# A four-layer graph network on one core: weighted in-degrees of the last layer summed in the first layer's edge stage, as three bf16 columns behind the pair counts

**Trace summary.** How to read it: one execution, slowest core, us unless ns; L and a number is a source line. 1 busy time by engine, 2 the same in 40 slices (tenths; PEclk the granted TensorE clock), 3 DMA queues, 4 the chain that set the end, 5 groups by cost and what they waited for, 6 DMA issues and landing times.

```text
span 1746.6 us, 18435 instructions
## 1 busy us (share of the span) xinstructions
PE 1499.2 (86%) x6007; PEld 917.9 (53%) x6008; DVE 858.3 (49%) x1813; ACT 580.3 (33%) x1236; POOL 435.4 (25%) x354
## 2 busy tenths in 40 slices
PE   6999772788899998869999988689776999998999
PEld 3455441756676675435555554355345644874444
DVE  2477665563122113256777644775677123661442
ACT  1155441511111111266777742443171201421000
POOL 1478771010000000552554100233000002840100
PEclk9999996678999999989999999799886999998999
DMA  9887676102767433762555101223001345530122
GB/s 329 318 272 233 211 240 253 59 30 86 235 217 255 143 111 115 184 135 60 103 109 114 31 1 61 73 72 108 0 5 33 121 168 192 157 85 24 49 72 91
DMA packets 117802, 225.06 MB, mean 129 GB/s; under 512 B 13392, under 2 KB 56016, under 8 KB 116960
## 3 DMA queue, kind: packets, MB, share of 16 engines
q1 hardware_dynamic: 78192, 117.03, 19.8%
q0 software_dynamic: 29952, 88.30, 18.5%
q10 hardware_dynamic: 9584, 18.79, 3.1%
HBM read 205.79 MB, written 18.28 MB: 128 GB/s over the span
## 4 chain that ended last, share of the span: by engine, by line
PE 62%; DVE 17%; issue 9%; DMA 5%; ACT 4%; POOL 3%; SPq 0%; DVEq 0%; POOLq 0%; ACTq 0%
PE bank L1743 21%; PE bank L1995 8%; PE bank L2293 5%; PE bank L2249 4%; PE bank L2008 4%; PE bank L1901 3%; PE bank L1795 2%; PE bank L2029 2%; DMA edge_rows<-edge_destination_rows,dstc 1%; DVE work L1387 1%; DVE stats L1029 1%; DVE edge_rows L1083 1%; DVE edge_rows L1081 1%; PE bank L1892 1%; PE bank L1843 1%
## 5 line engine op out<-in xcount | busy, mean ns | idle before, releaser
L600 POOL TENSOR_TENSOR rstd<-varp,half 128x1 f32<-128x1 f32 x36 | 29.0, 805 | 816.6 <-DVE varp L1031 816.6
L1743 PE MATMUL bank<-wring,hold 128*128 128x512 f32 x384 | 175.3, 604 | 14.7 <-DVE hold L1357 14.7
L1743 PE MATMUL bank<-wring,xT 128*128 128x512 f32 x288 | 129.6, 609 | 7.1 <-DMA wring<-in_L_gnn_Ww 3.7
L1743 PEld LDWEIGHTS bank<-wring,hold 128*128 128x128 f32 x384 | 72.9, 193 | 96.8 <-issue 74.9
L1302 DVE SCALAR_TENSOR_TENSOR big<-bank,b1e,big 128x128 f32<-128x128 f32 (+1 forms) x64 | 24.5, 383 | 155.1 <-ACT big L791 155.1
L742 ACT ACTIVATE leak<-bank 128x512 f32<-128x512 f32 x96 | 52.1, 595 | 136.3 <-PE bank L1892 136.3
L1743 PEld LDWEIGHTS bank<-wring,xT 128*128 128x128 f32 x288 | 55.9, 195 | 77.6 <-issue 73.6
L1901 PE MATMUL bank<-leak,wsel 128*8 128x256 f32 x384 | 88.8, 385 | 0.4 <-DVE logit L1099 0.4
L2293 PE MATMUL bank<-wring,xT 128*128 128x512 f32 x192 | 87.5, 602 | 0.0
L644 POOL DMA_INDIRECT ring<-message_destination_rows,dstc x48 | 82.0, 1708 | 16.2 <-issue 14.3
L637 POOL DMA_INDIRECT ring<-message_source_rows,srcc x48 | 51.8, 1079 | 123.0 <-PE bank L2068 94.3
(11 more groups left out here) (336 smaller groups left out, 3242.1 us busy)
## 6 DMA issues: line engine op xcount, KB each, us to landing
wring<-in_L_ffn_W SPq DMA_DIRECT2D x64, 512.0 KB, 4.7
more<-in_L_ffn_W SPq DMA_DIRECT2D x48, 512.0 KB, 5.6
wring<-in_L_ffn_experts SPq DMA_DIRECT2D x16, 512.0 KB, 4.4
wring<-in_L_gnn_W SPq DMA_DIRECT2D x12, 512.0 KB, 4.8
pair_logits<-leak ACTq DMA_DIRECT2D x3, 1536.0 KB, 12.0
pair_logits_odd<-leak ACTq DMA_DIRECT2D x3, 1536.0 KB, 14.3
big<-pair_logits SPq DMA_DIRECT2D x3, 1536.0 KB, 13.4
edge_rows<-pair_logits_odd SPq DMA_DIRECT2D x3, 1536.0 KB, 16.6
```

Source lines behind the costliest of these rows:

```text
L1743: last = pe.matmul(out, lhs(k), rhs(k), start=(k == 0), stop=(k == n - 1))
```

**Old kernel.**

| what | value |
|---|---|
| time, median of 3 (lowest to highest) | 1748.99 us (1744.02 to 1749.3) |
| the profiled execution: time, span | 1748.29 us, 1746.6 us |
| busy: PE, PEld, DVE, ACT, POOL | 1499.2, 917.9, 858.3, 580.3, 435.4 us |
| chain that ended last: PE, DVE, issue, DMA, ACT, POOL | 62%, 17%, 9%, 5%, 4%, 3% |
| share of that chain at L2249, the last layer's message sums | 4% |
| share of that chain at L1901, L1892, the first layer's edge stage | 3%, 1% |
| L1000, ScalarE's high part of a message tile, mean | 724 ns |

**Computes.**

```python
def _L3_gnn_ref(x, edge_index, edge_type, edge_weight, ...):
    src, dst = (edge_index[0], edge_index[1])
    xs = x[src]
    total_msg = jnp.zeros_like(xs)
    for r in range(NUM_REL):                      # 4
        w_r = jnp.where(edge_type == r, edge_weight, 0.0)
        total_msg = total_msg + (xs @ W_rel[r] + b_rel[r]) * w_r[:, None]
    agg = jax.ops.segment_sum(total_msg, dst, num_segments=n)
    deg = jax.ops.segment_sum(edge_weight, dst, num_segments=n)
    agg = agg / jnp.maximum(deg, 1.0)[:, None]
    h = x @ W_self + b_self + agg
    x1 = _layer_norm(x + h, ln1_g, ln1_b)
...
```

**Patch.** The degrees are now summed in the first layer. The edge weight is split into three bf16 parts at the kernel's start, by four small VectorE operations. In the first layer's edge stage each of the 144 counting matmuls is followed by one of three columns with the same weights, into columns 384 to 386 of the same bank; three small reductions keep the result in `degree`. In the last layer the 144 two-column matmuls, the matmul that zeroed their bank, the split of the edge weight and the reduction are gone, and the waits of the final update are now one for each block.

```diff
@@ VectorE, start of the kernel
             step(dve.scalar_tensor_tensor(pair[:, :], srcf[:, :], float(NODES), dstf[:, :], ALU.mult, ALU.add), pairs_r)
+            step(dve.tensor_copy(edge_weight[:, :, 0], ewc[:, :]))
+            step(dve.tensor_tensor(weight_left, ewc[:, :], edge_weight[:, :, 0], ALU.subtract))
+            step(dve.tensor_copy(edge_weight[:, :, 1], weight_left))
+            step(dve.tensor_tensor(edge_weight[:, :, 2], weight_left, edge_weight[:, :, 1], ALU.subtract), wdeg_r)
@@ VectorE, behind the first layer's edge stage
             for t in range(NT):
                 step(dve.tensor_copy(count[:, t, :], bank[5 + t][:, 0:NODES]))
+                step(dve.tensor_reduce(degree[:, t:t + 1], bank[5 + t][:, NODES:NODES + 3], AX.X, ALU.add))
@@ VectorE, last graph layer
-            step(dve.tensor_copy(wdeg[:, :, 0], ewc[:, :]))
-            step(dve.tensor_tensor(wdeg[:, :, 1], ewc[:, :], wdeg[:, :, 0], ALU.subtract), wdeg_r)
...
-            dve.wait_ge(agg_g, 2 * NT + 1)
-            step(dve.tensor_reduce(small1[:, 0, :], bank[3][:, 0:2 * NT].rearrange("p (t c) -> p t c", c=2), AX.X, ALU.add))
-            step(dve.tensor_scalar(small1[:, 0, :], small1[:, 0, :], 1.0, None, ALU.max))
+            step(dve.tensor_scalar(small1[:, 0, :], degree[:, :], 1.0, None, ALU.max))
             step(dve.reciprocal(small1[:, 0, :], small1[:, 0, :]))
             for t in range(NT):
+                dve.wait_ge(agg_g, NT + t + 1)
                 step(dve.scalar_tensor_tensor(y[:, t, :], bank[t][:, :], small1[:, 0, t:t + 1], y[:, t, :], ALU.mult, ALU.add))
@@ TensorE, first layer, count_pairs(e)
+                if e == 0:
+                    pe.wait_ge(wdeg_r, 1)
                 for t in range(NT):
-                    last = pe.matmul(bank[5 + t][:, 0:NODES], ebf[:, e % 4, 1, t * P:(t + 1) * P], ebf[:, e % 4, 0, :],
-                                     start=(e == 0), stop=(e == ET - 1), skip_group_check=True)
+                    ends = ebf[:, e % 4, 1, t * P:(t + 1) * P]
+                    pe.matmul(bank[5 + t][:, 0:NODES], ends, ebf[:, e % 4, 0, :],
+                              start=(e == 0), stop=(e == ET - 1), skip_group_check=True)
+                    last = pe.matmul(bank[5 + t][:, NODES:NODES + 3], ends, edge_weight[:, e, :],
+                                     start=False, stop=(e == ET - 1), skip_group_check=True)
                 last.then_inc(count_g, 1)
@@ TensorE, last graph layer
-            pe.wait_ge(wdeg_r, 1)
             pe.wait_ge(rel_r, 4 * NT)
-            pe.matmul(bank[3][:, 0:2 * NT], zeros[:, :], zeros[:, 0:2 * NT], start=True, stop=False, skip_group_check=True)
...
                         if (n, p) == (ET - 1, 1):
                             last.then_inc(agg_g, 1)
-                    last = pe.matmul(bank[3][:, 2 * t:2 * t + 2], lhs, wdeg[:, bass.ds(at + n, 1), :].rearrange("p a b -> p (a b)"),
-                                     start=False, stop=(n, t) == (ET - 1, NT - 1), skip_group_check=True)
-                last.then_inc(agg_g if n == ET - 1 else m_used, 1)
+                if n < ET - 1:
+                    last.then_inc(m_used, 1)
```

More of the change, by code:

```diff
@@ L173, in build @@
         crowd = sb("crowd", [P, EXPERTS], I32)
+        degree = sb("degree", [P, NT])
         with ExitStack() as third:
@@ L201, in build @@
             big = sb("big", [P, NT, NODES * HEADS], within=second)
-            wdeg = sb("wdeg", [P, ET, 2], F32R, within=second)
         with ExitStack() as second:
@@ L245, in build @@
         known = node_rows1[:, 0, :, :].rearrange("p t n -> p (t n)").rearrange("p (m n) -> p m n", m=KT)
+        edge_weight = work[:, 2, 3, 256:256 + 3 * ET // 2].bitcast(BF16).rearrange("p (e c) -> p e c", c=3)
+        weight_left = work[:, 2, 3, 384:384 + ET]
         qsum = sb("qsum", [P, 2, 12])
@@ L285, in build @@
         mask_r, pos_g = sem("mask_ready"), sem("position_product")
-        weighed, wdeg_r = map(sem, ("weighed_ready", "edge_weights_split"))
+        weighed, wdeg_r = map(sem, ("weighed_ready", "edge_weight_in_three_parts"))
         out_done = sem("out_written")
```

**Effect.** New time over old: 0.9924, so faster.

| | before | after |
|---|---|---|
| median of 5 runs | 1748.77 us | 1731.76 us |
| lowest to highest | 1743.96 to 1749.3 us | 1729.49 to 1740.16 us |
| profiled execution, time and span | 1748.29, 1746.6 us | 1740.16, 1738.4 us |

The ratio of the times is 0.9924 with a 95% interval of 0.9901 to 0.9947, so the change makes the kernel faster by about 13 us, and by 9 to 17 us within the interval; the medians lie 17 us apart. The profiled execution of the changed kernel is its longest of the five, so its stretches are compared one by one, not by its span.

The account below looks back on a forecast made before the run. It took GpSimd's gathers, 1.73 us a tile, as the last loop's next bound once TensorE lost a load: 1749.0 - 5 - 1.4 - 1 + 1 = 1742.5 us; predicted 1742.0 us, range 1732 to 1749.

Parts of the forecast that it names:

- TensorE has no gaps in the loop, its three loads fill it: Last graph layer's loop: 144 blocks in 84 us, 0.58 us each, filled by three weight loads of 188 ns (0.56 us).
- Two loads need at least 0.38 us a block, so TensorE could give back 0.15 to 0.2 us: Last layer's loop: with one load and matmul removed, TensorE alone could give back 21 to 28 us.
- The gathers come next at 1.43 + 0.30 us, so only 5 us are gained in the loop: Last layer's loop: GpSimd issues gathers back to back, 1.73 us a tile, so the loop ends near 1557.2, not 1562.1.
- the landing: End of the last layer's loop: last gather's issue ends at 1550.6, its data lands about 3.8 us later, at 1554.4.
- the gathers giving way: Last layer's loop: if gathers no longer hold at 1.73 us, TensorE sets the pace and the time is near 1730.
- The sum: Whole kernel: 1749.0 less 5 (loop), 1.4 (behind it) and 1 (faster gathers), plus 1 (first layer), given as 1742.5 us.
- the first layer's cost: First layer's edge stage: added loads and small matmuls nearly hidden in TensorE's wait; where not, about 1 us lost.
- the gathers' gain beside less busy engines: Last layer's loop: gathers may run a little faster beside a less busy TensorE and VectorE, 1 us more gained.
- 1.4 us behind the loop: After the last layer's loop: three small VectorE operations leave the chain and the first block's update starts earlier, 1.4 us gained.
- Six small matmuls cost 0.5 to 0.6 us a pair in the first layer, hidden in a wait of 0.68 us: First layer's edge stage: six added loads and small matmuls per pair of tiles nearly fit TensorE's wait for VectorE.

**Why the prediction was right on the direction and took the gain too small.**

The cause of the gain is the loop of the last graph layer, where TensorE was the limit before and after. A block is the sums of one tile of 128 edges for one third of the nodes. With three weight loads and matmuls it took 0.578 us, with two it takes 0.453: 0.125 us for each of the 143 blocks from the first to the last, 17.8 us, of which 2.3 us are lost again at the loop's start, where the first gathers set the pace. With 1.6 us from the end of the loop, and 0.2 us lost before its first matmul (15.5 + 1.6 - 0.2 by rounded numbers), the stretch from the first gather to the update fell from 91.1 to 74.3 us, 16.8 us. A kernel with only the last layer's part of the change had this gain (layer 133.1 us instead of 150.7, time ratio 0.9918), one with only the first layer's part had none (151.3 us, 1.0021 with an interval of 0.9998 to 1.0045). The whole change measured 0.9924 (0.9901 to 0.9947), 1731.76 us against 1748.77; 16.8 us would be 0.9904, inside that interval near its lower end.

- **"TensorE has no gaps in the loop, its three loads fill it": right.** Three loads of 188 ns are 0.564 of the 0.578 us. The matmul of two columns is far too short to cover the next load. Widened to 256 columns it left a block at 0.587 us, so its columns were not what it cost. That the load is, is read from the rows and was not tested apart.
- **"Two loads need at least 0.38 us a block, so TensorE could give back 0.15 to 0.2 us": too much.** The block went to 0.453 us: with two loads the matmuls of 512 columns, 0.227 us apart, take the time, and 188 ns of load hide behind each. The gain was 0.125 us. The bound used the loads alone and left the matmuls out. The kernel before already showed their pace: the same two matmuls of an earlier layer (L2082) start at 871.73, 871.96 and 872.19 us, 0.23 us apart.
- **"The gathers come next at 1.43 + 0.30 us, so only 5 us are gained in the loop": wrong, and the step that made the forecast too small.** The 1.43 us was the duration under this loop's rhythm, taken for a property of the gather. Each gather started 0.14 us after VectorE's operation for the low part of the message, which takes 0.75 us, and ended 0.82 us after it. The held gather and the gap of 0.30 us took 1.73 us, one tile of TensorE, so the next fell on the same spot. With that operation cut to 64 columns the gathers took 0.94 us, and the loop was no faster (91.7 us). In the changed kernel a gather takes 1.05 us, held a little by the one-hot operation, and with the gap 1.36 us, again one tile of TensorE; left alone it would take 0.95 + 0.30 = 1.25 us. The step also counted the landing, 3.8 us, from the end of the last gather's issue, where the profile counts it from the start: the data landed at 1552.9 us, not at 1554.4, so its own reasoning gives 6.4 us and not 5. The likeliest case was put at 1742 us for this reason, 10 us above the measured 1731.76. The median lies 0.24 us below the lower end of the range, 1732; the ratio of 0.9924 would give 1735.7 us, inside it. The range came so near because it allowed for the gathers giving way: that case was named, near 1730 us, and was the right one.
- **The sum:** 1749.0 - 5 - 1.4 - 1 + 1 is 1742.6, not 1742.5. Of its two terms of 1 us, the first layer's cost shows in no run, and the gathers' gain beside less busy engines, which was the right direction, was 0.37 us a tile.
- **"1.4 us behind the loop": right.** The time from the last high-part matmul's start to the update fell by 1.6 us; with one wait for all three blocks put back, 1.27 us of them were gone.
- **"Six small matmuls cost 0.5 to 0.6 us a pair in the first layer, hidden in a wait of 0.68 us": hidden, but the size was wrong.** Start to start, a counting matmul with its follower takes 0.188 us against 0.163 for the counting matmul alone (six of them in 1.14 us), so the additions cost 0.15 us a pair; the wait shrank from 0.68 to 0.55 us and the pair kept 7.54 us. The later pairs of the stage are longer and uneven with and without the additions, 7.5 to 12.5 us. The bf16 loads take 96 ns, about half of the others. The Trainium skill, page "TensorE: Matmul & The Clock Gate", section "Weight-path perf modes — Fast Weight Load (FWL) and DoubleRow", says that a load of 128 weights that are not FP32 gets a fast path, about twice as quick by its measurement; the trace agrees, with 96 ns for bf16 and 188 ns for the four-byte one-hot. So the move also went to weights that load in half the time. Whether the first layer's part costs a few microseconds in the whole kernel stays open, as the runs vary by more than that.

On the held gathers the Trainium skill has a rule, page "SBUF — State Buffer", section "Who interferes with whom": a VectorE instruction with two inputs in SBUF contends with a GpSimd instruction that reads SBUF, the ports that they share are an exclusive lock, and the order of issue decides who blocks. The traces agree in part. The low-part operation has two such inputs, the gathered row and the high part, and held a gather that began after it. But the one-hot operation, which has one input beside a number for each partition, held gathers too: in the changed kernel they begin 0.17 us into it and take 1.05 us instead of 0.95. Cut to 8 columns in the kernel before, it left the gathers at 1.43 us, because there they began during the low-part operation. And a gather that began first did not block that operation, which took 0.75 us in both kernels.

**What to carry to other kernels.**

A matmul with few columns costs the weight load that it leaves exposed, so count loads and look at what each matmul in front can hide: here 2 columns cost 0.125 us, 256 cost 0.13, and beside a bf16 matmul of 384 columns three columns cost 0.025. Sums that depend on inputs alone can be moved to a stage where the limiting engine waits for another. A duration that, with its gap, just equals the period of the loop can come from a rhythm and need not be a limit: before taking it as the next bound, look for the shortest instance of the same instruction (0.95 us in the trace before the change) and at what runs when it begins.

**What the runs showed of the hardware that was not expected.**

A gather issued by GpSimd takes 0.95 us, or longer when it begins during certain VectorE operations. Four starts, one from the loop before, two from the early part of the changed kernel's loop and one from its middle:

```profile
1497.20 0.75 DVE L1624 SCALAR_TENSOR_TENSOR ml<-big,ewc,mh 128x512 fp32r<-128x512 f32 x1 [0.41 <-ACT mh L1000]
...
1497.34 1.43 POOL L678 DMA_INDIRECT big<-relation_rows,rrow  x1 [0.30 <-issue]
```

```profile
1501.72 0.95 POOL L680 DMA_INDIRECT big<-relation_rows,rrow  x1 [0.30 <-issue]
1502.98 0.95 POOL L680 DMA_INDIRECT big<-relation_rows,rrow  x1 [0.30 <-issue]
...
1501.81 0.75 DVE L1629 SCALAR_TENSOR_TENSOR ml<-big,ewc,mh 128x512 fp32r<-128x512 f32 x1 [0.21 <-ACT mh L1002]
...
1503.16 0.75 DVE L1629 SCALAR_TENSOR_TENSOR ml<-big,ewc,mh 128x512 fp32r<-128x512 f32 x1 [0.26 <-ACT mh L1002]
```

```profile
1518.79 0.41 DVE L1636 TENSOR_SCALAR em<-iota,dstf 128x384 fp32r<-128x384 f32 x1
...
1518.96 1.06 POOL L680 DMA_INDIRECT big<-relation_rows,rrow  x1 [0.30 <-DVE ml L1629]
```

The first gather began 0.14 us into the low-part operation, which had 0.61 us left, and took 0.48 us longer than 0.95. The next two began 0.09 and 0.18 us ahead of theirs and took 0.95 us, though the operation ran during most of them. The last began 0.17 us into the one-hot operation, which had 0.24 us left, and took 0.11 us longer. The first and the last ended 0.82 us after the operation did.

This holds in all eight traces. For the 285 gathers that began at least 0.09 us into one of these two operations the duration is, within 0.01 us, the larger of 0.95 us and 0.82 us plus what the operation had left. Eight that began up to 0.08 us into one took 0.95 us. It is as if only the first 0.13 us of a gather's issue could be held, and a shift of a tenth of a microsecond decides it. The kind of operation matters: six gathers that began during an addition of a PSUM bank and a row of SBUF, with 0.32 us of it left, took 0.95 us.

This also explains the rhythm. A held gather ends 0.82 us after the operation, the next begins 0.30 us later, and what is left of the next operation then fills the rest of the tile: 0.82 + 0.30 + 0.61 = 1.73 us before, 0.82 + 0.30 + 0.24 = 1.36 us after. The gathers take on TensorE's period in both kernels and look like a limit in both.
